# Scores on row tiles of 64 rows, q copied once, layer norm on ScalarE, the root's steps on GpSimd, and new orders

## The chip, the cores and the metric

The kernel runs on one core of a Trainium2 chip. Its engines are TensorE (PE; its weight loads are PEld), VectorE (DVE), ScalarE (ACT), GpSimd (POOL) and SyncE (SP), which starts most transfers. The metric is the device time of one execution in microseconds (us); lower is better.

## The reference

The input x is 8 x 256 x 128. A modulated layer norm feeds a causal attention of 8 heads of 128 (first phase), and its result a small transformer of six layers (second phase, most of the time), whose layers are, in float32:

```python
x = attn_layer(shift_tokens(x), Wqkv[i], q_scale[i], k_scale[i], Wo[i]) + x
x = ffn_layer(shift_tokens(x), ln_g[i], ln_b[i], W1[i], b1[i], W2[i], b2[i]) + x
```

`attn_layer` has 16 heads of 64. q and k are divided by their length, scaled and rotated. Each window of 32 queries sees the 64 keys of its own and the window before: scores times 8, a band mask, softmax, times v, and `@ Wo`. `ffn_layer` is a layer norm, `@ W1 + b1`, `a * gelu(gate)`, `@ W2 + b2`. `shift_tokens` moves half of the features one token on.

## The kernel before, in words

The second phase works on chunks: chunk c is one batch entry, 256 tokens in two tiles of 128. Eight chunks make a layer, and two chunks a pair (p); the feed-forward part runs once per pair, on four tiles. Every engine runs a program written out by hand: `pair_pe`, `pair_act`, `pair_dve` and `pair_pool` list what an engine does in one pair, and `stream` repeats them 24 times, with `remainder` for the last two pairs' rests. A pair's program holds the projections and the attention of chunks c = 2p and c + 1, the rest of chunk c - 1, the shift and statistics of the feed-forward part of pair p - 1 and the matmuls of that of pair p - 2. So the order on each engine is fixed. Semaphores (`wait_ge`, `then_inc`) tie the engines together, and the eight banks of PSUM, given out by the tables at the top (`PROJ_BANK`, `SCORE_BANK`, ...), decide what must be free before a matmul may write.

One chunk goes this way. POOL copies x (`xt_copy`), PE turns and shifts it (`xt_turn`), ACT and DVE split it into a high and a low part. Twelve products of 128x512 (`proj`, three matmuls each) give q, k and v for two groups of eight heads. ACT squares, DVE sums squares and multiplies by cosine and sine, POOL adds (`rotate_add`). `norm_step` computes one over the root of the squares' sums for the whole chunk in nine small steps on DVE. POOL multiplies by it (`normalise`), PE turns the result (`turn`), and ACT copies it (`turn_copy`).

The copies of q write a block diagonal: qd holds, for each pair of heads and each window, 64 columns, of which the upper 64 rows fill one half and the lower 64 rows the other, the rest being zero. One matmul with all 128 rows so gives two heads' scores for a window:

```python
i = e.matmul(o[64 * (w % 2):64 * (w % 2) + 64, lo:lo + 64],
             qd[g][:, 2 * s + p2, w, :],
             kT[g][:, 2 * s + p2, WIN * w:WIN * w + 2 * WIN], ...)
```

A unit (u, four per chunk) is a mask matmul that fills a bank and 16 such matmuls. Even and odd windows write the lower and the upper 64 partitions, which are different column tiles of the array. DVE takes the maximum (`row_max`) and subtracts it (`less_max`), ACT takes the exponential, DVE sums and inverts, POOL multiplies (`soft_norm`), PE turns the weights (`turn_p`), ACT copies them into a block diagonal pt (`copy_p`), and PE multiplies with v (`values`, eight matmuls on column tiles of 64 for each pair of heads). ACT copies the result, PE applies Wo, DVE adds to x. Since `vs`, v shifted by 32 tokens, crosses partitions, SP makes it by transfers.

The feed-forward part: PE shifts (line 1289), DVE takes mean and variance, POOL the inverse root (lines 320 and 322), DVE normalises (`l_norm`, line 1337), POOL adds b2 to x (`l_bias`, line 1351), PE turns, ACT scales, PE makes six products, ACT takes Gelu, DVE multiplies, PE applies W2, and DVE adds to x (`m_add`).

## Time and profile before

| | us |
|---|---|
| median of 3 runs | 1964.57 (1964.4 to 1967.45) |
| the profiled execution, its own time | 1965.16 |
| its span | 1963.4 |
| PE busy | 1874.6 (95%), 21027 records |
| PE weight loads | 1510.2 (77%) |
| DVE busy | 1643.9 (84%) |
| ACT busy | 1390.9 (71%) |
| POOL busy | 1378.3 (70%) |

The shares are means over both phases. The second phase begins near 272 us. A busy PE is not PE at its peak: matmuls are pipelined and their ends are modelled, so the pace of work is read from the starts of neighbouring records. A float32 matmul leaves two records, one with bfloat16 operands or the split parts (`xsh`, `w_high` and so on) one, a turn one.

### The profile page before, as it was taken

What the parts mean: (1) busy time and instruction counts of PE and PEld (TensorE: products, weight loads), DVE (VectorE), ACT (ScalarE), POOL (GpSimd) and SP (SyncE); (2) the same over time, 40 slices, a digit from 0 to 9 for tenths busy, and PEclk for the clock granted to TensorE, in tenths of its full rate; (3) what the DMA queues carried; (4) which work ended last, traced back from release to release, by engine and by line L of the source; (5) the groups of instructions that cost most, each with busy time, mean ns of one, the idle gap of its engine ahead of it and who ended that gap; (6) DMA issues with size and microseconds to landing.
All of it is one profiled execution on the core that took longest, in us unless ns stands there. A gap on an engine that the chain in (4) does not pass through costs nothing. (4 is left out here: it accounts for less than half of the span.)

```text
span 1963.4 us, 54531 instructions
## 1 busy us (share of the span) xinstructions
PE 1874.6 (95%) x21027; PEld 1510.2 (77%) x21027; DVE 1643.9 (84%) x3362; ACT 1390.9 (71%) x2676; POOL 1378.3 (70%) x1394
## 2 busy tenths in 40 slices
PE   7999868999999999999999999999999999999996
PEld 5888747778777877887787788778778877877874
DVE  5887757898898888889888988988898898889873
ACT  4777736776777677777767777777777677677762
POOL 4777757776877677777768767777776687676661
PEclk8999989999999999999999999999999999999998
DMA  4000011110111111110101211011111101110100
GB/s 133 2 1 2 1 45 42 34 36 21 52 45 49 31 30 30 55 50 23 49 21 30 65 33 50 21 39 56 44 28 40 30 21 39 32 51 20 38 22 22
DMA packets 46293, 70.32 MB, mean 36 GB/s; under 512 B 15567, under 2 KB 29781, under 8 KB 46037
## 3 DMA queue, kind: packets, MB, share of 16 engines
q1 hardware_dynamic: 44564, 64.73, 11.3%
q8 instruction: 170, 2.79, 0.6%
q10 hardware_dynamic: 1472, 2.10, 0.3%
q14 instruction: 87, 0.70, 0.1%
HBM read 21.72 MB, written 1.05 MB: 12 GB/s over the span
## 5 line engine op out<-in xcount | busy, mean ns | idle before, releaser
L1094 POOL TENSOR_TENSOR ra<-ra,rb 128x512 f32<-128x512 f32 x384 | 487.6, 1282 | 70.1 <-DVE rb L1090 68.3
L1132 POOL TENSOR_TENSOR qn<-ra,rs 128x512 f32<-128x512 f32 x384 | 394.2, 1049 | 53.7 <-DVE rs L1125 53.7
L1206 POOL TENSOR_TENSOR pr<-pr,rl 128x512 f32<-128x512 f32 x192 | 200.4, 1044 | 268.2 <-DVE rl L1200 268.2
L1069 DVE TENSOR_REDUCE ss<-sq 128x8 f32<-128x512 f32 x384 | 259.5, 676 | 16.8 <-ACT sq L1058 11.6
L1196 DVE TENSOR_REDUCE sm<-pr 128x8 f32<-128x512 f32 x192 | 130.4, 679 | 13.9 <-ACT pr L1192 13.9
L1192 ACT ACTIVATE pr<-dif 128x512 f32<-128x512 f32 x192 | 121.5, 633 | 21.9 <-PE pT L1212 13.8
L1222 ACT COPY pt<-pT 64x512 f32<-64x512 f32 x144 | 83.0, 577 | 64.8 <-PE pT L1212 64.0
L1337 DVE TENSOR_SCALAR early<-fx,fmv,frs 128x128 f32<-128x128 f32 x96 | 69.5, 783 | 43.0 <-POOL frs L322 43.0
L1240 PE MATMUL pS<-pt,vs 128*64 128x64 f32 x1536 | 101.8, 229 | 0.4 <-ACT pt L1222 0.4
L1240 PEld LDWEIGHTS pS<-pt,vs 128*64 128x64 f32 x1536 | 77.4, 137 | 29.5 <-issue 28.5
L492 POOL TENSOR_TENSOR ra<-ra,rb 128x512 f32<-128x512 f32 x64 | 81.5, 1291 | 24.9 <-DVE rb L488 24.9
L1240 PE MATMUL pS<-pt,v 128*64 128x64 f32 x1536 | 96.1, 222 | 0.0
L1260 PE MATMUL pQ<-woB,early 128*128 128x128 f32 x768 | 95.8, 278 | 0.0
L1058 ACT ACTIVATE sq<-pP 128x512 f32<-128x512 f32 x72 | 43.2, 601 | 73.4 <-PE pP L1050 71.5
L1141 PE MATMUL pP<-eye,qn 128*128 128x128 f32 x576 | 89.3, 278 | 4.8 <-ACT kT L1152 2.3
L1260 PE MATMUL pQ<-woB,oT 128*128 128x128 f32 x768 | 93.6, 275 | 0.0
L558 POOL TENSOR_TENSOR pr<-pr,rl 128x128 f32<-128x128 f32 (+1 forms) x128 | 67.1, 546 | 35.1 <-DVE rl L552 34.9
L1260 PEld LDWEIGHTS pQ<-woB,early 128*128 128x128 f32 x768 | 89.4, 192 | 2.0 <-ACT early L1392 0.5
L1260 PEld LDWEIGHTS pQ<-woB,oT 128*128 128x128 f32 x768 | 89.5, 192 | 0.0
L1169 PEld LDWEIGHTS pM<-kT,qd 128*64 128x64 f32 x2304 | 73.0, 138 | 18.5 <-issue 18.5
L1222 ACT COPY pt<-pS 64x512 f32<-64x512 f32 x96 | 55.5, 578 | 42.6 <-PE pS L1212 42.0
L1156 ACT COPY qd<-pQ 64x512 f32<-64x512 f32 x144 | 83.7, 582 | 1.7 <-PE pQ L1141 0.8
(346 smaller groups left out, 6224.6 us busy)
## 6 DMA issues: line engine op xcount, KB each, us to landing
vs<-v SPq DMA_DIRECT2D x96, 384.0 KB, 3.3
wqkvA<-in_L_ffn_Wqkv SPq DMA_DIRECT2D x18, 512.0 KB, 5.0
vs<-v SPq DMA_DIRECT2D x96, 64.0 KB, 3.0
woB<-in_L_ffn_Wo SPq DMA_DIRECT2D x6, 512.0 KB, 4.0
w<-in_L_ffn_W SPq DMA_DIRECT2D x6, 341.0 KB, 2.9
out<-x SPq DMA_DIRECT2D x4, 256.0 KB, 2.3
x<-in_L_attn_x SPq DMA_DIRECT2D x1, 768.0 KB, 8.2
w<-in_L_ffn_W SPq DMA_DIRECT2D x12, 64.0 KB
```

Of the source, the lines that this page charges most:

```text
L492: e.tensor_tensor(ra[:, j, :], ra[:, j, :], rb[:, j % 2, :], ALU.add).then_inc(a_ad.sem, 1)
L1069: e.tensor_reduce(ss[:, j, :], sq[:, j % 2, :].rearrange("p (h d) -> p h d", d=DB), AX.X, ALU.add).then_inc(b_ss.sem, 1)
L1094: e.tensor_tensor(ra[:, j, :], ra[:, j, :], rb[:, j % 2, :], ALU.add).then_inc(b_ad.sem, 1)
L1132: e.tensor_tensor(qn[:, j % 4, :].rearrange("p (h d) -> p h d", d=DB), ra[:, j, :].rearrange("p (h d) -> p h d", d=DB), rs[:, c % 2, 8 * j ...
L1141: i = e.transpose(o[:, p * P:(p + 1) * P], qn[:, j % 4, p * P:(p + 1) * P], ident)
L1156: i = e.copy(qd[g][64 * s:64 * s + 64, :, 4 * t:4 * t + 4, WIN * s:WIN * s + WIN], w[64 * s:64 * s + 64, :].rearrange("p (h w q) -> p h w ...
L1192: e.activation(pr[:, s, :], dif[:, s, :], ACT.Exp, scale=8.0).then_inc(b_ex.sem, 1)
L1196: e.tensor_reduce(sm[:, u % 2, :], groups(pr[:, u % 2, :]), AX.X, ALU.add).then_inc(b_sm.sem, 1)
L1206: e.tensor_tensor(y, y, rl[:, s, :].unsqueeze(2).to_broadcast([P, 8, 64]), ALU.mult).then_inc(b_pn.sem, 1)
L1222: i = e.copy(dst[64 * h:64 * h + 64, :, h, :], src[64 * h:64 * h + 64, :, :])
L1240: i = e.matmul(o[64 * h:64 * h + 64, t, :, par, :], (v if par else vs)[g][:, t, lo:lo + 64], pt[:, u % 2, 2 * p2 + t, par, :, WIN * h:WIN ...
L1260: i = e.matmul(o[:, t * M:(t + 1) * M], oT[c % 2][:, k, t * P:(t + 1) * P], woB[:, k, :], start=(k == 0), stop=(k == PAIRS - 1))
```

## The change

Scores are now made by group g (two per chunk) instead of by unit. q is copied once, without the block diagonal, and each matmul uses 64 rows of the array (one head) and 32 columns (one window); the two heads of a pair write two banks, four windows the four quarters of the partitions. The keys and scores are the same, but laid out otherwise, so copies into pt and the mask's table change too. The softmax works in place, with four buffers where it had two. The root of the norm keeps two steps on DVE and has ten on POOL, which computes it with two-operand steps. `l_norm` moves to ACT, for which POOL makes the bias (two steps more). `xt_copy` goes, and PE reads x itself; `l_bias` goes, and b2 becomes a row of W2, met by a row of ones in gT. The clearing of qd at the start of the second phase goes; pt is twice as large and is cleared in the first phase. All four orders and all bank tables are new. In the code the core is:

```diff
-NORM = 9
+NORM = 12
...
-        qd = [sb(f"qd{g}", [P, 4, NW, 2 * WIN]) for g in range(GROUPS)]
+        qT = [sb(f"qT{g}", [P, 4, T]) for g in range(GROUPS)]
...
-                for s in range(2):
-                    i = e.copy(qd[g][64 * s:64 * s + 64, :, 4 * t:4 * t + 4, WIN * s:WIN * s + WIN],
-                               w[64 * s:64 * s + 64, :].rearrange("p (h w q) -> p h w q", h=4, w=4))
-                i.then_inc(b_tc.sem, 1)
+            dst = kT[g][:, :, WIN + t * P:WIN + (t + 1) * P] if isk else qT[g][:, :, t * P:(t + 1) * P]
+            e.copy(dst, w.rearrange("p (h q) -> p h q", h=4)).then_inc(b_tc.sem, 1)
...
+            o = [banks[SCORE_BANK[c % 2][2 * g + h]] for h in range(2)]
+            for h in range(2):
+                e.matmul(o[h], ident16[:, :], maskB[:, :], start=True, stop=False, skip_group_check=True)
+            for k in range(4):
+                for a in range(2):
+                    lo = (2 * k + a) * 2 * WIN
+                    for j in range(4):
+                        w = 4 * (j // 2) + 2 * a + j % 2
+                        for h in range(2):
+                            r = slice(64 * h, 64 * h + 64)
+                            i = e.matmul(o[h][WIN * j:WIN * j + WIN, lo:lo + 2 * WIN],
+                                         qT[g][r, k, WIN * w:WIN * w + WIN],
+                                         kT[g][r, k, WIN * w:WIN * w + 2 * WIN],
+                                         start=False, stop=True, skip_group_check=True)
             i.then_inc(b_S.sem, 1)
...
-            if p2 == 0:
-                e.wait_ge(b_pc.sem, b_pc.at(it, u))
-            if pair == 0:
+            if k == 0:
+                e.wait_ge(b_pc.sem, b_pc.at(it, 2 * g + 1))
...
+            elif n in (2, 8):
+                e.tensor_tensor(t, y, x_, ALU.mult).then_inc(b_rs.sem, 1)
+            elif n in (3, 9):
+                e.tensor_tensor(t, t, y, ALU.mult).then_inc(b_rs.sem, 1)
             elif n == 4:
-                e.scalar_tensor_tensor(t, t, -10.0 / 3.0, t, ALU.add, ALU.mult).then_inc(b_rs.sem, 1)
+                e.tensor_scalar(p, t, -10.0 / 3.0, None, ALU.add).then_inc(b_rs.sem, 1)
...
             inverse_root(e, f_rs, it, frs[:, :], fmv[:, :, 1], fnt[:, :])
+            e.wait_ge(f_rs.sem, f_rs.at(it, 1))
+            e.tensor_tensor(fnb[:, :], fmv[:, :, 0], frs[:, :], ALU.mult).then_inc(f_rs.sem, 1)
+            e.wait_ge(f_rs.sem, f_rs.at(it, 2))
+            e.tensor_scalar(fnb[:, :], fnb[:, :], -1.0, None, ALU.mult).then_inc(f_rs.sem, 1)
...
-                i = e.tensor_scalar(fln[:, t, :], fx[:, t, :], fmv[:, t, 0:1], frs[:, t:t + 1],
-                                    ALU.subtract, ALU.mult)
+                i = e.activation(fln[:, t, :], fx[:, t, :], ACT.Identity, bias=fnb[:, t:t + 1], scale=frs[:, t:t + 1])
...
+            if n == 2:
+                k += 1
...
-            for g in range(GROUPS):
-                i = e.memset(qd[g][:, :, :, :], 0.0)
-            i.then_inc(b_z.sem, 1)
+            e.memset(gT[64:P, 2, :], 1.0)
...
+            k = FCH[2]
+            e.dma_start(w2[k:k + 1, 2, :], b2[bass.ds(l, 1), :]).then_inc(e_w2.sem, 16)
```

On PE, at the turn from one pair to the next, before (L1165 is the mask, L1169 the scores, L989 to L992 the turned x, L1141 `turn`, L1357 the feed-forward turn):

```order
L1050 MATMUL pS<-w_high,xsl 128x512
L1165 MATMUL pM<-maskB,ident 128x512
L1169 MATMUL pM<-kT,qd 64x64 x16
L1141 MATMUL pQ<-eye,qn 128x128 x4
L989 MATMUL pT<-eye,xcur 64x128 x2
L990 MATMUL pT<-eye,xcur 64x128
L991 MATMUL pT<-eye,xcur 64x128
L992 MATMUL pT<-eye,xcur 64x128
L1165 MATMUL pQ<-maskB,ident 128x512
L1169 MATMUL pQ<-kT,qd 64x64 x16
L1357 MATMUL pS<-eye,early 128x128 x4
```

On PE in the change, in the second half of a pair (its own line numbers: L1208 `turn_p`, L1158 mask, L1166 scores, L1235 `values`):

```order
L1208 MATMUL pT<-eye,sp 128x128 x4
L1208 MATMUL pS<-eye,sp 128x128 x4
L1158 MATMUL pQ<-maskB,ident 128x512 x2
L1166 MATMUL pQ<-kT,qT 32x64 x64
L1235 MATMUL pP<-pt,vs 64x2x32 x2
L1235 MATMUL pP<-pt,v 64x2x32 x2
L1235 MATMUL pP<-pt,vs 64x2x32 x2
L1235 MATMUL pP<-pt,v 64x2x32 x2
L1235 MATMUL pP<-pt,vs 64x2x32 x2
L1235 MATMUL pP<-pt,v 64x2x32 x2
```

Two units' scores stand together, both masks first, and values of a whole group follow in one run; in before, units stand apart and values come in runs of one or two pairs of heads. A row of scores before is a block of 64 query columns, now of 32.

On DVE before, the root of chunk c (L1109 to L1125) stands in one piece between the last sum of squares and the next rotation:

```order
L1004 TENSOR_TENSOR xsl<-pT,xsh 128x256
L1109 TENSOR_SCALAR sx<-ss 128x64
L1113 TENSOR_SCALAR nt<-sx 128x64
L1116 SCALAR_TENSOR_TENSOR nt<-nt,sx 128x64
L1118 SCALAR_TENSOR_TENSOR nt<-nt 128x64
L1120 SCALAR_TENSOR_TENSOR nt<-nt 128x64
L1122 SCALAR_TENSOR_TENSOR nt<-nt 128x64
L1116 SCALAR_TENSOR_TENSOR nt<-nt,sx 128x64
L1118 SCALAR_TENSOR_TENSOR nt<-nt 128x64
L1125 SCALAR_TENSOR_TENSOR rs<-nt 128x64
```

On POOL in the change the steps from the third on stand in one piece ahead of the first `normalise`:

```order
L1201 TENSOR_TENSOR sp<-sp,rl 128x512
L1105 TENSOR_TENSOR nt<-nt,sx 128x64
L1107 TENSOR_TENSOR nt<-nt 128x64
L1109 TENSOR_SCALAR nt<-nt 128x64
L1111 TENSOR_TENSOR nt<-nt 128x64
L1113 TENSOR_SCALAR nt<-nt 128x64
L1115 TENSOR_TENSOR nt<-nt 128x64
L1105 TENSOR_TENSOR nt<-nt,sx 128x64
L1107 TENSOR_TENSOR nt<-nt 128x64
L1117 TENSOR_SCALAR nt<-nt 128x64
L1120 TENSOR_TENSOR rs<-nt 128x64
L1127 TENSOR_TENSOR qn<-ra,rs 128x512 x4
```

The first two steps stay on DVE; POOL holds the other ten in a row, and whatever follows them on POOL is queued behind.

## Rows read from the trace of the kernel before

**Rows 1.** Stretches: from:to, length, busy us of PE, PEld, DVE, ACT, POOL, clock.

```profile
932.14:1000.06 67.92, 67.72 (x821) 54.64 (x817) 59.87 (x119) 50.03 (x90) 48.05 (x47) 1.00 0.13 37
1000.06:1069.99 69.93, 68.15 (x820) 54.53 (x817) 59.92 (x116) 52.60 (x95) 53.50 (x51) 1.00 0.10 28
...
sum 273.67, PE 271.30 PEld 218.43 DVE 241.11 ACT 203.29 POOL 199.83; mean PE 67.83 PEld 54.61 DVE 60.28 ACT 50.82 POOL 49.96
```

**Rows 2.** Timeline of PE (start, length, us): the shift matmul, first and 23rd pair.

```profile
385.59 0.48 PE L1289 MATMUL pQ<-xr,eye 128*128 128x256 f32 x1
...
1888.96 0.48 PE L1289 MATMUL pQ<-xr,eye 128*128 128x256 f32 x1
```

**Rows 3.** Timeline of PE: a projection, a run of values, the next projection.

```profile
1037.23 0.39 PE L1050 MATMUL pT<-w_low,xsh 128*128 128x512 f32 x1
1037.46 0.40 PE L1050 MATMUL pT<-w_high,xsl 128*128 128x512 f32 x1
1037.79 0.34 PE L1240 MATMUL pS<-pt,vs 128*64 128x64 f32 x4
1037.95 0.29 PE L1240 MATMUL pS<-pt,v 128*64 128x64 f32 x4
...
1039.59 0.29 PE L1240 MATMUL pQ<-pt,v 128*64 128x64 f32 x4
1039.81 0.50 PE L1050 MATMUL pM<-w_high,xsh 128*128 128x512 f32 x1
```

**Rows 4.** Timeline of PE: one unit of scores, its mask and what follows.

```profile
1020.98 0.38 PE L1165 MATMUL pM<-maskB,ident 128*128 128x512 bf16 x1
1021.28 1.15 PE L1169 MATMUL pM<-kT,qd 128*64 128x64 f32 x32
1022.37 0.50 PE L1050 MATMUL pP<-w_high,xsh 128*128 128x512 f32 x1
```

**Rows 5.** Timeline of PE: that unit's scores in the first 10, then 40 ns.

```profile
1021.28 0.27 PE L1169 MATMUL pM<-kT,qd 128*64 128x64 f32 x1
...
1021.28 0.28 PE L1169 MATMUL pM<-kT,qd 128*64 128x64 f32 x2
```

**Rows 6.** Timeline of PE: the turned x of one chunk.

```profile
1011.28 0.32 PE L989 MATMUL pT<-eye,xcur 128*64 128x128 f32 x1
1011.30 0.32 PE L990 MATMUL pT<-eye,xcur 128*64 128x128 f32 x1
1011.44 0.27 PE L989 MATMUL pT<-eye,xcur 128*64 128x128 f32 x1
...
1011.55 0.27 PE L989 MATMUL pT<-eye,xcur 128*64 128x128 f32 x1
```

**Rows 7.** Groups by line on ACT: count | busy us, mean ns | idle before.

```profile
L1156 ACT COPY qd<-pQ 64x512 f32<-64x512 f32 x144 | 83.7, 582 | 1.7 <-PE pQ L1141 0.8
...
L999 ACT CAST xsh<-pT 128x256 fp32r<-128x256 f32 x48 | 17.9, 374 | 35.5 <-PE pT L992 23.6 <-DVE qd L2083 11.3
```

**Rows 8.** Groups by line on DVE: layer norm, root.

```profile
L1337 DVE TENSOR_SCALAR early<-fx,fmv,frs 128x128 f32<-128x128 f32 x96 | 69.5, 783 | 43.0 <-POOL frs L322 43.0
...
L1125 DVE SCALAR_TENSOR_TENSOR rs<-nt 128x64 f32<-128x64 f32 x48 | 30.0, 625 | 1.7
L1116 DVE SCALAR_TENSOR_TENSOR nt<-nt,sx 128x64 f32<-128x64 f32 x96 | 22.2, 231 | 3.3
```

**Rows 9.** Groups by line on POOL: sum, root, copy of x, small steps.

```profile
L1094 POOL TENSOR_TENSOR ra<-ra,rb 128x512 f32<-128x512 f32 x384 | 487.6, 1282 | 70.1 <-DVE rb L1090 68.3
...
L322 POOL TENSOR_TENSOR frs<-fnt,neg_half 128x4 f32<-128x4 f32 x24 | 24.9, 1037 | 2.0
L981 POOL COPY xcur<-xr 128x256 f32<-128x256 f32 x48 | 21.4, 445 | 45.1 <-PE pT L992 44.6 <-POOLq L313 0.5
...
L647 POOL TENSOR_TENSOR xr<-early 128x256 f32<-128x256 f32 x8 | 5.9, 740 | 1.4 <-POOL early L643 1.4
...
L320 POOL TENSOR_SCALAR fnt<-fmv 128x4 f32<-128x4 f32 x24 | 5.5, 229 | 14.5 <-DVE fmv L1324 14.5
```

More of the change, by code:

```diff
@@ L443, in masks @@
             e.tensor_copy(maskB[:, :], mask_f[:, 1, :]).then_inc(e_set.sem, 1)
+            for n in range(1, 2 * GROUPS):
+                e.memset(pt[:, n // 2, n % 2, :, :, :], 0.0)
         def a_low(e, b):
@@ L1238, in values @@
                     for h in range(2):
[L1239 to L1242 removed]
+                        f = k * P + 64 * h
+                        i = e.matmul(o[64 * h:64 * h + 64, t, :, par, :], (v if par else vs)[g][:, t, f:f + 64],
+                                     pt[:, g, h, 4 * k + 2 * t + par, :, :],
+                                     start=(k % 2 == 0 and t == 0 and par == 0), stop=True, skip_group_check=True)
             i.then_inc(b_pv.sem, 1)
@@ new lines, in pair_pe @@
+            if on(p):
+                e.wait_ge(b_xs.sem, b_xs.at(l * B + c, 0))
+            if on(p - 1):
+                turn(e, l, c - 1, 5)
+                e.wait_ge(b_pc.sem, b_pc.at(l * B + c - 2, 2))
+            if on(p):
+                proj(e, l, c, 1)
+            if on(p - 2):
+                e.wait_ge(f_xs.sem, f_xs.at(l * FP + p - 2, 0))
+            if on(p):
+                proj(e, l, c, 2)
+            if on(p - 1):
+                e.wait_ge(b_tc.sem, b_tc.at(l * B + c - 1, 4))
@@ new lines, in pair_dve @@
+            if on(p - 2):
+                m_add(e, l, p - 2)
+            if on(p - 1):
+                out_add(e, l, c - 1)
+            if on(p):
+                rotate_cos(e, l, c + 1, 7)
+                row_max(e, l, c, 2)
+                less_max(e, l, c, 2)
+                row_max(e, l, c, 3)
+                less_max(e, l, c, 3)
+                rotate_sin(e, l, c + 1, 7)
+            if on(p) and last(p):
+                scaled_rope(e, l + 1)
+            if on(p):
+                row_sum(e, l, c, 2)
+                row_inverse(e, l, c, 2)
+                row_sum(e, l, c, 3)
+                row_inverse(e, l, c, 3)
@@ new lines, in pair_dve, with pair_pool @@
+            if on(p - 1):
+                l_stats(e, l, p - 1)
+            if on(p):
+                row_max(e, l, c + 1, 0)
+                less_max(e, l, c + 1, 0)
+            if on(p - 1):
+                l_moments(e, l, p - 1)
+        def pair_pool(e, l, p, on):
+            c = 2 * p
+            if on(p - 1):
+                rotate_add(e, l, c - 1, 6)
+            if on(p - 1) and last(p - 1):
+                split_low(e, l + (p - 1) // FP + 1, 1, 2)
+            if on(p - 1):
+                normalise(e, l, c - 1, 5)
+                normalise(e, l, c - 1, 6)
+                rotate_add(e, l, c - 1, 7)
+                normalise(e, l, c - 1, 7)
+            if on(p - 2):
+                l_root(e, l, p - 2)
+            if on(p - 1):
+                soft_norm(e, l, c - 1, 0)
+            if on(p):
+                rotate_add(e, l, c, 0)
+                rotate_add(e, l, c, 1)
+            if on(p - 1):
+                soft_norm(e, l, c - 1, 1)
+            if on(p):
+                rotate_add(e, l, c, 2)
+                rotate_add(e, l, c, 3)
+                rotate_add(e, l, c, 4)
+                rotate_add(e, l, c, 5)
+            if on(p - 1):
+                soft_norm(e, l, c - 1, 2)
+                soft_norm(e, l, c - 1, 3)
+            if on(p):
+                rotate_add(e, l, c, 6)
@@ new lines, in pair_pool @@
+            if on(p) and last(p):
+                split_low(e, l + 1, 0, 0)
+            if on(p):
+                normalise(e, l, c, 3)
+            if on(p) and last(p):
+                split_low(e, l + 1, 0, 1)
+            if on(p):
+                rotate_add(e, l, c + 1, 1)
+                normalise(e, l, c, 4)
+                rotate_add(e, l, c + 1, 2)
+            if on(p) and last(p):
+                split_low(e, l + 1, 0, 2)
+            if on(p):
+                rotate_add(e, l, c + 1, 3)
+                normalise(e, l, c, 5)
+                normalise(e, l, c, 6)
+                rotate_add(e, l, c + 1, 4)
+                normalise(e, l, c, 7)
+                rotate_add(e, l, c + 1, 5)
@@ L1902, in pair_dve @@
+            if on(p) and last(p):
+                split_low(e, l + 1, 1, 0)
+            if on(p):
+                soft_norm(e, l, c, 0)
+            if on(p) and last(p):
+                split_low(e, l + 1, 1, 1)
+            if on(p):
+                soft_norm(e, l, c, 1)
                 norm_step(e, l, c + 1, 2)
```

852 lines of the change are left out of this document (350 added, 502 removed).

## The prediction

> **What bounds the kernel now.** I read the stretches first. One turn of the main loop, a pair of chunks, takes 67.92 us, and 69.93 at a layer's start [rows 1]; each row gives the engines' busy time in it. PE is busy 67.72 of 67.92 us, DVE 59.87, ACT 50.03, POOL 48.05; the sum row's means over four pairs are PE 67.83, DVE 60.28, ACT 50.82, POOL 49.96. So PE stands still for 0.2 us per pair, and nothing else is near. The first and last start of the shift matmul of line 1289 confirm the pace: 1888.96 less 385.59 over 22 pairs is 68.34 us [rows 2]. The granted clock of these stretches is 1.00, which is 2.4 GHz. A gain must therefore come out of PE's own work, and it counts almost in full until another engine needs as long.
>
> Next, where PE loses time without working: the single starts in its timeline. In a run of values [rows 3], four records (a float32 matmul leaves two) take 0.117 us, so 0.0293 each. But 0.33 us pass from the start of the projection's last matmul to the first of the run, where its like takes 0.23; the run's first four take 0.16; and the next projection starts 0.10 late. A run of matmuls on column tiles of 64 thus costs 0.10 + 0.045 + 0.10 = 0.24 us beside its work. A unit of scores says the same [rows 4]: its mask takes 0.30 where 512 columns take 0.23, and 32 records take 1.09 where 32 x 0.0293 is 0.94; 0.22 in all.
>
> **The change, PE, boundaries.** By the order, a pair of before has 19 such runs (8 units of scores, 11 of values or turned x), 19 x 0.24 = 4.56 us. The change has 8: four groups of scores and four runs of values, one of them with both turned x. At two places values follow scores at once, which saves one change of 0.10 each if going from one tile shape to another costs what going from the full array does: 8 x 0.24 - 0.20 = 1.72. Gain 2.84 us per pair.
>
> **PE, the scores themselves.** Before: 8 units x 32 x 0.0293 = 7.5 us. The change has 4 groups x 64 matmuls x 2 = 512 records of half the rows, on eight tiles (two of 64 rows, four of 32 columns each). The trace has no row tile, so this is bounded. Lower end: each tile goes at its own pace, two records side by side in 0.0585 us, and all eight overlap: 64 rounds x 0.0585 = 3.74 us. Upper end: eight tiles are no better than two, 512 x 0.0293 = 15.0 us. I choose by how two tiles behave. Of a unit's scores the first record alone spans 0.27 us, the first two together 0.28 [rows 5]: the second starts 0.01 after the first. In the turned x [rows 6] line 990, later in the program, starts 0.02 after the first record of 989 and ahead of 989's others, and 989 keeps its 0.11 per record. So PE starts whatever has a free tile and a second tile costs the first nothing. Eight starts at 7 to 10 ns fill 0.06 to 0.08 us, about a tile's own 0.0585. I take 0.07: 64 x 0.07 = 4.5 us, a gain of 3.0 per pair.
>
> The Trainium skill speaks against this: TensorEngine Tiling, Performance Considerations (Instruction Overhead), says that each matmul carries some 60 cycles whatever its size, and that a dimension already small should give no tiling factor. At 2.4 GHz that is an estimate of 25 ns, so 12.8 us for the 512 records, which is the first rival below with that page's price. The 0.01 us between two starts speaks against such a floor across tiles; no row here shows it with eight. The Trainium skill's TensorE: Matmul & The Clock Gate, Part 3 (The mechanism), has tiles starting about 4 ns apart; by that the 3.74 us would hold.
>
> Masks (8 per pair in both), projections, turns, values and the output matmuls keep their number and shape. The 86th row of the second layer adds no column, so I cost it at nothing.
>
> **ACT.** 8 of 16 copies of q go, at 0.582 us [rows 7]: 4.65 us per pair. Four normalisations of 128x128 come; a cast of 256 columns takes 0.374, so at most that and at least its half; I take 0.35, 1.4 us. ACT falls to about 47.6, and this lies beside PE's work. At the start of the stream ACT also stops waiting for the clearing of qd (11.3 us, most of it the barrier); the two clearings leave the way there, some 2 us once.
>
> **DVE.** The layer norm's four instructions go, 4 x 0.783, and of the root six of at most 0.231 and one of 0.625 per chunk [rows 8]: 3.13 + 2 x 2.01 = 7.2 us. DVE falls from 60.3 to 53.1, and its wait for POOL's root (43.0 us over the run) goes too.
>
> **POOL.** Ten small steps per chunk come. POOL's two-operand work takes 0.740 us for 256 columns and 1.282 for 512 [rows 9], so 0.33 for 64 on that line; with one operand the nearest is 0.229 for 4 columns, say 0.28. A step that needs the one before waits 0.083 (2.0 us in 24). 7 x 0.33 + 3 x 0.28 + 10 x 0.083 = 4.0 us, 8.0 per pair; the layer norm's two further steps 0.6. Away go the two copies of x, 0.9, and the bias, 1.28. POOL: 49.96 + 8.6 - 2.2 = 56.4. Bounds: at 0.23 a step 54.6, at 0.74 64.8. These steps lie beside PE's work as long as POOL stays under PE's pace; if not, see the third rival. SP swaps one small transfer per layer for another, and asks for W1 and W2 one transfer of v earlier; v's transfer behind that wait is needed only by the values at the pair's end, so I cost it at nothing; if it came late, PE would wait there once per layer.
>
> **Sum.** PE per pair: 2.84 + 3.0 = 5.84 us. What is late next is POOL, at 56.4 of 62.1 (91%, now 74%) and in program order, and DVE at 86%; I keep back 0.4 us per pair, twice what PE stands still now. 5.44 x 23 (the first of 24 pairs lacks its predecessors, and PE waits there anyway) = 125, and 2 at the start: 127. The profiled execution took 1965.16 us, span 1963.4; less 127 is 1838. The median of 1964.57 is 0.6 lower, which I leave.
>
> **Rivals.** First, slower: eight tiles start no faster than two. At 0.0293 per record the scores rise by 7.5 and the boundaries give 2.84: 4.66 x 24 = 112, 2077 us. The point from which it decides is (7.5 + 2.84) / 512 = 20 ns per record. For it: no run of the trace goes faster than 29 ns per record. Against: that is also the pace of two tiles at 58 ns each, which explains it without a limit. By the 60 cycles of the Trainium skill's TensorEngine Tiling, Performance Considerations, the scores would rise by 5.3, and the time, as an estimate, be 1965 + 24 x (5.3 - 2.84) = 2024.
>
> Second, half: only the row halves or only the columns overlap, four at a time. The scores stay at 7.5, and 2.84 - 0.4 is left: 1965 - 56 - 2 = 1907. For it: rows show tiles of different columns only.
>
> Third, POOL becomes the bound: with 0.74 a step it needs 64.8, and about 66 with its waits; 2 x 23 less, 1917. For it: POOL waited 18 us per pair, but in order, behind DVE. Against: its 4-column step took 0.229.
>
> Fourth, the change doesn't give what it should: a group's two units are now handed to DVE at once, so the first comes one unit later, 1.39 us at four places, 5.6 per pair. If the new order hides none, that eats the 5.84: about 1960. Against: DVE has 9 us free at the new pace.
>
> **Chances.** Forecast 0.47 (its own range 1800 to 1890: lower end 24 x (2.84 + 3.76) + 2 = 160 off; upper end 2 us per pair of new waits). Half 0.13, POOL 0.08, handing over 0.08, slow starts 0.24. About 0.2%, 4 us, is what a measurement can tell here: faster 0.47 + 0.13 + 0.08 + 0.02 = 0.70, same 0.05, slower 0.25. The range runs from 1800 to 2025: about half of the slow case lies beyond it, and 0.05 below.
>
> **What would show it.** Right: a group's 128 records span about 1.1 us; some 8 runs per pair; the shift matmuls 62 to 63 us apart; POOL's small steps near 0.3 us and POOL at about 90% of a pair; PE still busiest. Wrong: records 20 ns or more apart through a group (first rival), 15 ns (second), PE idle after POOL's normalisation (third) or DVE idle before the row maximum (fourth).

## The result, and the profile after

The changed kernel takes 1956.8 us (median of 20 runs, 1945.37 to 1965.78); the kernel before takes 1965.16 (20 runs, 1963.75 to 1967.45). The ratio is 0.9958, with a 95% interval of 0.9946 to 0.997: 0.42% faster. Forecast were 1838 us. The range held the time and the sign is right, but of a gain of 127 us there are 8. One thing stands out before any profile is read: the kernel before scatters by 3.7 us over 20 runs, the changed one by 20. The profiled execution is its slowest (1965.78 us, span 1964.0); what the two traces show is where time goes, not the difference of the medians.

Of the page of the changed kernel, part 1 (busy us, share of the span, instructions), two lines of part 2 (tenths in 40 slices) and one of part 3 (DMA queue, kind: packets, MB, share):

```profile
PE 1779.8 (91%) x27171; PEld 1460.4 (74%) x27171; DVE 1468.1 (75%) x2932; ACT 1297.2 (66%) x2580; POOL 1495.1 (76%) x1850
...
PE   6999867899899999899999899998999999999985
...
PEclk9999988999999999999999999999999999999998
...
q8 instruction: 217, 3.56, 0.7%
```

The same line of the kernel before:

```profile
q8 instruction: 170, 2.79, 0.6%
```

PE is no longer full: slices of 8 stand all over the stream. And the queue that brings instructions moved 217 packets of 16 KB instead of 170. That was on the page of before and I had not read it.

The stretches, one pair of chunks each, answer to [rows 1] (columns: the stretch and its length, busy time and count of PE, PEld, DVE, ACT, POOL, PEclk, DMA share, GB/s):

```profile
945.12:1012.04 66.92, 62.52 (x1074) 51.33 (x1073) 53.34 (x104) 46.23 (x86) 52.81 (x65) 1.00 0.10 30
...
1080.55:1154.13 73.58, 65.30 (x1074) 53.47 (x1073) 53.73 (x103) 46.76 (x87) 55.37 (x68) 0.95 0.19 58
1154.13:1217.85 63.72, 62.26 (x1075) 51.42 (x1074) 50.98 (x100) 46.17 (x86) 51.88 (x65) 1.00 0.15 39
```

PE's work did fall almost to what was forecast: 62.3 us in a pair without many holes, where it was 67.8 and 62.0 was forecast. But pairs now last anything from 62.4 to 73.6 us (mean 67.91 over 22 pairs, by the first starts of the shift matmul as in [rows 2]), where before the plain ones were alike to 0.1 us. What PE's work gave came back as PE standing still. The waits name where (engine, tile and line that waited, for what: us in all, times, longest us):

```profile
PEld pQ L1166 <- issue: 60.0, 85, 3.0
...
PE pQ L1166 <- issue: 27.0, 13, 2.9
...
PEld pO L1166 <- issue: 15.9, 9, 3.3
PE pO L1166 <- issue: 13.2, 7, 3.2
```

L1166 is the matmul of the scores, and "issue" means that no semaphore explains the wait. Two groups of scores show it, the first whole, the second with a hole (weight loads in the timeline: start, us, engine, line, operands, count, idle time before):

```profile
949.84 1.32 PEld L1166 LDWEIGHTS pQ<-kT,qT 64*32 64x32 f32 x128 [0.42 <-issue]
...
1222.54 1.17 PEld L1166 LDWEIGHTS pQ<-kT,qT 64*32 64x32 f32 x111 [0.42 <-issue]
1226.73 0.19 PEld L1166 LDWEIGHTS pQ<-kT,qT 64*32 64x32 f32 x17 [3.02 <-issue]
```

The first is the forecast come true: 128 loads and matmuls in 1.3 us. In the second, 111 are through in 1.17 us, then nothing for 3.02 us, then the last 17. No wait stands inside a group in the program. 22 of the 96 groups (four in each of 24 pairs) have such a hole of 1.5 to 3.4 us. Further holes stand in the values that follow two of a pair's four groups. Each of these ends 1.2 to 1.7 us after a packet of the instruction queue has landed. For the hole of 3.02 us, this is the queue's one packet between 1224.3 and 1225.5 us (queue, kind: packets, MB, share):

```profile
q8 instruction: 1, 0.02, 4.8%
```

From here on, a "late block" is a gap of over 0.7 us between the starts of two neighbouring records of PE that ends in this way. Counted over the 22 pairs, the kernel before has none, the changed kernel 40, together 70 us.

A long hole costs more than itself. Around that of 3.4 us at 1106.2, in slices of 2 us:

```profile
1106.00:1108.00 2.00, 0.44 (x45) 0.27 (x26) 0.95 (x2) 0.68 (x2) 1.08 (x1) 1.00 0.09 18
1108.00:1110.00 2.00, 0.39 (x32) 0.39 (x33) 0.00 (x0) 0.00 (x0) 0.00 (x0) 0.69 0.00 0
1110.00:1112.00 2.00, 2.00 (x44) 1.73 (x28) 1.36 (x3) 0.36 (x1) 0.00 (x0) 0.50 0.04 8
1112.00:1114.00 2.00, 2.00 (x25) 1.35 (x25) 1.81 (x4) 1.50 (x4) 0.70 (x1) 0.50 0.00 0
1114.00:1116.00 2.00, 2.00 (x48) 1.99 (x44) 1.90 (x4) 0.56 (x2) 1.50 (x2) 0.61 0.00 0
```

While PE stands, the granted clock falls to 0.50, that is 1.2 GHz, and stays there for some 5 us of full work after the hole. This is why the pair 1080.55:1154.13 has 65.30 us of PE work and a clock of 0.95, and its neighbour 62.26 at 1.00. Over the whole run the clock is 0.970, before 0.987.

### The profile page after: what moved, and what is told of

Its sections match the earlier page's. It is cut to its first block and busy times, and to the rows that moved or that the text cites. A ratio compares the mean times of both kernels' runs of the same rounds, so it can differ in the third digit from the quotient of the medians.

```text
span 1964.0 us, 66385 instructions
## 1 busy us (share of the span) xinstructions
PE 1779.8 (91%) x27171; PEld 1460.4 (74%) x27171; DVE 1468.1 (75%) x2932; ACT 1297.2 (66%) x2580; POOL 1495.1 (76%) x1850
## 5 line engine op out<-in xcount | busy, mean ns | idle before, releaser
L1201 POOL TENSOR_TENSOR sp<-sp,rl 128x512 f32<-128x512 f32 x192 | 199.9, 1043 | 54.4 <-DVE rl L1196 40.4
L1177 DVE TENSOR_REDUCE mx<-pQ 128x8 f32<-128x512 f32 x120 | 81.9, 683 | 108.1 <-PE pQ L1166 97.8
L1192 DVE TENSOR_REDUCE sm<-sp 128x8 f32<-128x512 f32 x192 | 128.5, 669 | 35.6 <-ACT sp L1188 32.5
L1166 PEld LDWEIGHTS pQ<-kT,qT 64*32 64x32 f32 x7680 | 98.0, 108 | 60.0 <-issue 60.0
L1166 PE MATMUL pQ<-kT,qT 64*32 64x64 f32 x7680 | 112.6, 231 | 27.0 <-issue 27.0
L1188 ACT ACTIVATE sp<-sp 128x512 f32<-128x512 f32 x192 | 121.7, 635 | 18.8 <-DVE sp L1183 18.5
L1255 PE MATMUL pO<-woB,oT 128*128 128x128 f32 x768 | 96.0, 278 | 0.9 <-ACT oT L1245 0.9
L1255 PEld LDWEIGHTS pO<-woB,oT 128*128 128x128 f32 x768 | 89.4, 192 | 5.0 <-issue 5.0
L1166 PE MATMUL pO<-kT,qT 64*32 64x64 f32 x3072 | 73.6, 226 | 13.2 <-issue 13.2
L1183 DVE TENSOR_TENSOR sp<-pQ,mx 128x512 f32<-128x512 f32 x120 | 82.5, 687 | 2.5
L1073 DVE TENSOR_TENSOR ra<-pQ,rope 128x512 f32<-128x512 f32 x120 | 81.8, 681 | 2.2 <-POOL qn L1127 2.2
```

What stands on the lines that cost most here:

```text
L1166: i = e.matmul(o[h][WIN * j:WIN * j + WIN, lo:lo + 2 * WIN], qT[g][r, k, WIN * w:WIN * w + WIN], kT[g][r, k, WIN * w:WIN * w + 2 * WIN], s ...
L1177: e.tensor_reduce(mx[:, u, :], groups(banks[SCORE_BANK[c % 2][u]]), AX.X, ALU.max).then_inc(b_mx.sem, 1)
L1183: e.tensor_tensor(groups(sp[:, u, :]), groups(banks[SCORE_BANK[c % 2][u]]), mx[:, u, :].unsqueeze(2).to_broadcast([P, 8, 64]), ALU.subtrac ...
L1188: e.activation(sp[:, u, :], sp[:, u, :], ACT.Exp, scale=8.0).then_inc(b_ex.sem, 1)
L1192: e.tensor_reduce(sm[:, u, :], groups(sp[:, u, :]), AX.X, ALU.add).then_inc(b_sm.sem, 1)
L1201: e.tensor_tensor(y, y, rl[:, u, :].unsqueeze(2).to_broadcast([P, 8, 64]), ALU.mult).then_inc(b_pn.sem, 1)
```

## The experiments

Theory A: PE eats a group of scores (260 instructions) and the values behind it faster than instructions come in blocks of 256, and waits for the next block. Theory B: the pace is set elsewhere (whole groups handed to DVE, POOL's longer chain), and the holes stand where PE would have waited anyway.

All sixteen in one table. "Late blocks" is the count and sum over 22 pairs as defined above; "pair" is the mean of 22 pairs; the ratio is to the kernel before. half_records, two_tiles and no_shift_dma leave out or mix part of the products, as their expectations say; the others compute the whole result.

| kernel | us | ratio (95%) | late blocks | pair |
|---|---|---|---|---|
| changed | 1956.8 | 0.9958 (0.9946, 0.997) | 40, 70 us | 67.9 |
| half_records | 1870.36 | 0.951 (0.9497, 0.9523) | 8, 10 | 64.0 |
| two_tiles | 1913.02 | 0.9732 (0.9719, 0.9745) | 2, 2 | 65.7 |
| split_groups | 1992.55 | 1.0134 (1.012, 1.0147) | 22, 29 | 69.1 |
| early_zero | 1955.59 | 0.9947 (0.9934, 0.9961) | 42, 70 | 67.7 |
| pad | 1951.86 | 0.9929 (0.9909, 0.995) | 42, 67 | 67.4 |
| split3 | 1970.01 | 1.0022 (1.0007, 1.0038) | 37, 59 | 67.9 |
| split_root | 2109.66 | 1.0737 (1.0719, 1.0755) | 13, 16 | 74.0 |
| two_right | 1983.18 | 1.0091 (1.0076, 1.0106) | 1, 2 | 68.8 |
| aligned | 1938.22 | 0.9864 (0.9848, 0.9881) | 3, 3 | 66.4 |
| aligned_off | 1937.02 | 0.9853 (0.983, 0.9875) | 6, 6 | 66.4 |
| aligned_best | 1925.47 | 0.9798 (0.9784, 0.9813) | 3, 4 | 66.1 |
| thin | 1909.91 | 0.972 (0.9704, 0.9737) | 3, 4 | 65.2 |
| thin_off | 1907.3 | 0.9704 (0.969, 0.9719) | 6, 8 | 65.2 |
| thin_best | 1896.74 | 0.9652 (0.9638, 0.9667) | 4, 5 | 64.9 |
| no_shift_dma | 1935.43 | 0.9856 (0.9836, 0.9875) | 41, 59 | 66.5 |
| drift | 1947.99 | 0.9914 (0.9899, 0.9929) | 36, 48 | 67.0 |

### Is it the number of instructions? half_records, two_tiles

```diff
-                for a in range(2):
-                    lo = (2 * k + a) * 2 * WIN
+                lo = 2 * k * 2 * WIN
+                for a in range(1):
...
-                            i = e.matmul(o[h][WIN * j:WIN * j + WIN, lo:lo + 2 * WIN],
+                            i = e.matmul(o[h][WIN * j:WIN * j + WIN, lo:lo + 4 * WIN],
```

> The changed kernel, with a score group of half as many instructions: 32 products with 128 moving columns each instead of 64 products with 64 (64 records and 64 weight loads a group instead of 128 and 128, as many columns in all, on the same eight tiles). Half of the windows' products are left out and the others go past their band, so the output isn't the reference's. Theory A (TensorE runs out of instructions: a score group and the values behind it are eaten faster than blocks of 256 instructions arrive, and a group waits for the next block): no hole of over 0.9 us is left inside a score group (22 of 96 in the changed kernel, 48 us), pairs come down to 62 to 64 us and the time to 1850 to 1890 us. Theory B (the pace of a pair is set by handing whole groups to VectorE, or by GpSimd's longer chain, and the holes stand where TensorE would have waited anyway): the time stays at 1945 to 1966 us, with the wait under another name.

1870.36 us, as theory A said; no late block is left in a group of scores, eight of up to 1.7 us in the values. The same groups are handed over to DVE as in the changed kernel, so theory B falls. Not all of the 86 us are holes, since PE also has some 1.5 us less work in a plain pair (60.8 instead of 62.3); the next kernel is free of that. A plain pair and a layer's first:

```profile
904.62:966.61 61.99, 60.77 (x819) 49.34 (x817) 51.77 (x102) 46.01 (x86) 53.00 (x66) 1.00 0.11 32
966.61:1034.51 67.90, 63.30 (x818) 50.38 (x817) 55.88 (x102) 48.64 (x91) 59.07 (x71) 0.97 0.10 29
```

The plain pair is the forecast pace. The layer's first pair is 5.9 us longer, where before it was 2.0 longer [rows 1]: a second, smaller miss.

two_tiles goes the other way, back to 128 rows and two tiles, 64 records a group:

```diff
+                for w in range(NW):
+                    lo, a = (k % 2) * 256 + (w // 2) * 64, 64 * (w % 2)
+                    i = e.matmul(o[k // 2][a:a + 64, lo:lo + 64],
+                                 qT[g][:, k, 64 * (w // 2):64 * (w // 2) + 64],
+                                 kT[g][:, k, WIN * w:WIN * w + 2 * WIN],
...
```

> The changed kernel with the row tiles alone undone: scores on two tiles of 128 rows and 64 columns again (64 records a group instead of 128), in whole groups, all else as changed. The products add both heads' rows here, so the output isn't the reference's. Theory A (instructions come too late behind 260 instructions eaten in under 2 us): the holes in score groups go, but a group's records take about 2.2 us instead of 1.27; pairs at 64 to 66.5 us and 1895 to 1945 us, below the changed kernel although TensorE has more to do. Theory B (another chain sets the pace): within 0.5% of the changed kernel, or slower by what TensorE has more to do (up to 2.4 us x 23 = 55 us, 1955 to 2015 us).

1913.02 us, theory A's place. Here more work is less time: PE has 64.0 us a pair instead of 62.3, and works through all of it:

```profile
921.02:985.36 64.34, 64.00 (x819) 53.52 (x816) 51.83 (x101) 46.12 (x86) 53.12 (x66) 1.00 0.11 31
```

It also prices the other terms. With the scores on two tiles as before, the rest of the change brings a plain pair from 67.92 to 64.33 us. The row tiles themselves are worth 0.6 us a group (median from first to last record, mask included: 2.42 us here, 1.82 in the changed kernel), 2.4 a pair.

### Which instruction? pad

64 small products, 128 instructions, in the warm-up at 2 us:

```diff
+            for n in range(64):
+                e.matmul(banks[n % 6][:, 0:8], zero16[:, 0:P], zero16[:, 0:8], start=True, stop=True)
```

> The changed kernel with 64 small products (128 instructions of TensorE, 8 columns each) added to its warm-up at 2 us, where it waits for the first loads until about 8 us. No work of the stream changes; only the place of every later instruction in the sequence moves by 128. Theory A (a hole is a wait for the next block of 256 instructions): the holes stay at the same counts of records from the program's start (one remainder by about 250), so in the code they lie 128 records earlier, other groups have them, and the time stays within the changed kernel's scatter, 1945 to 1970 us. Theory B (a hole belongs to a place of the kernel, a hand-over or a bank): the same groups have holes at the same records of the group as in the changed kernel.

1951.86 us, within the scatter. The holes moved. Of the 22 groups with a hole in the changed kernel and the 18 here, not one is the same. I numbered PE's instructions in the program: a float32 product is four (two loads, two matmuls), a transpose or a single-pass product two, a wait that stands alone one. The loads and matmuls so counted are 54342, as many as the page's records (2 x 27171). The first record behind a hole of over 0.9 us in scores or values then has the number 194 by 256 in 40 of 42 cases (one more has 195), and in 35 of 37 with pad (one more has 196), where the code under that number is another. I know of nothing else in the kernel with a period of 256 instructions.

Whether a hole opens depends on how many records of a group (loads and matmuls) lie ahead of that place, and on which group it is. In the traces of the changed kernel, pad and early_zero together, from the second pair on, the group that closes a pair (the third) never has one of over 0.7 us in it or behind it at 127 to 160 records, and always one of over 2 us at 162 to 240. The first group has none below 237 records, so the share of scores in a block doesn't decide alone.

### Spreading the scores: split_groups, split3, split_root

```diff
-                scores(e, l, c, 0)
+                scores(e, l, c, 0, (0, 1))
                 e.wait_ge(b_tc.sem, b_tc.at(l * B + c, 2))
                 proj(e, l, c + 1, 7)
+                scores(e, l, c, 0, (2, 3))
```

> The changed kernel, with each score group's 128 records in two halves and another step between them (a projection in three of the four groups of a pair, the layer norm's turn in the fourth), so that a block of instructions lasts longer; the same instructions in all, four more tile runs a pair (4 x 0.24 us). Theory A (instructions come too late): the holes in score groups get fewer and shorter, from 48 us to under 25 us, and the time comes to 1890 to 1940 us, the 22 us of the added tile runs paid. Theory B (another chain sets the pace, the holes are cover): the same time as the changed kernel or up to 25 us more, 1950 to 1990 us.

Late blocks halved, as expected, and the time rose by 36 us. The wait that took their place was on no list of mine. Projections 10 and 11, which had been moved between the halves, had covered the turn of the probabilities (L1210 here):

```profile
L1210 PE MATMUL pS<-eye,sp 128*128 128x128 f32 x384 | 59.8, 278 | 29.5 <-POOL sp L1203 17.4 <-ACT v L1052 12.1
```

Leaving those two in place and splitting two groups only:

> As split_groups, but only the two groups whose separator stands behind them anyway are split (the first group of an even image by the projection behind it, the second group of an odd image by the layer norm's turn); projections 10 and 11 stay where the changed kernel has them. Theory A with a cost (in split_groups the holes fell from 44 to 22 us, and the 35 us of waits of the turn of the probabilities for GpSimd came from projections 10 and 11, which had covered them): those waits go, the holes of the two split groups get rarer, 1930 to 1958 us. Rival (splitting a group itself costs, by its tile runs and by what follows late): 1965 to 1985 us.

Theory A's range missed, and the rival's holds it: 1970.01 us, late blocks 37 instead of 40 and 59 us instead of 70, with the same 67.9 us a pair. Two split groups gain nothing. Then split_groups with the root's steps taken off POOL:

> split_groups with ten steps of the root taken from GpSimd and put on VectorE behind the two that are there (the same twelve operations of 64 columns). GpSimd has some 6 us less to do in a pair, VectorE some 2 to 3 us more. Theory A with a cost (the turn of the probabilities waited for GpSimd's chain of root, normalising and softmax, once projections 10 and 11 no longer covered it): its waits fall from 35 us to under 12 us, and the time from 1992 to 1925 to 1965 us. Rival (that chain is not what the turn waits for, or VectorE becomes late): 1975 to 2000 us.

The worst miss: 2109.66 us. DVE needs 100 us more (1570.9 busy against 1470.4), 0.21 us a step, and PE waits for DVE: a projection (L1038) for the product behind Gelu, the masks (L1159) for the two additions to x:

```profile
PE pS L1038 <- DVE early L1392: 47.6, 22, 2.2
PE pQ L1159 <- DVE xr L1265: 41.5, 18, 2.4
PE pQ L1159 <- DVE xr L1412: 17.1, 5, 3.4
```

So in this order the root is worth having on POOL; order, banks and engines were fitted to each other. A step moved by hand pays elsewhere.

### The start, and the scores of before in full: early_zero, two_right

> The changed kernel with the three clears of pt (0.91 us each on VectorE, 21.9 to 24.9 us, behind the mask casts) moved to the start of VectorE's program, where it is idle from 3.3 to 9.4 us. Theory A2 (these clears push the whole first attention back: it starts 5.3 us later than in the kernel before, the stream 5.4 us later): 3 to 6 us less than the changed kernel, 1950 to 1954 us median. Rival (the start of the first attention is bound elsewhere): no difference to the changed kernel, 1955 to 1959 us.

In the changed kernel three clears of pt stand behind the mask casts, ahead of the first attention's rotations (timeline of DVE):

```profile
21.88 0.91 DVE L438 MEMSET pt<- 128x1024 f32 x1 [0.16 <-issue]
22.95 0.91 DVE L438 MEMSET pt<- 128x1024 f32 x1 [0.16 <-issue]
24.03 0.91 DVE L438 MEMSET pt<- 128x1024 f32 x1 [0.16 <-issue]
```

With them moved, the stream's first matmul starts at 271.0 us instead of 277.7 (before: 272.3). So the clears did push the start back. The time does not show it: the median is 1.2 us lower, in the rival's range, and the scatter does not let me call that a gain. The late blocks of the 22 pairs are as many as before.

> The whole computation: the changed kernel's order with the scores of the kernel before (q spread into blocks of 64 columns, two tiles of 128 rows), the clears at the start of VectorE's program, and the six subtractions of a layer's end that split its projection weights moved from GpSimd to VectorE. In two_tiles the first pair of a layer takes 68.9 us and the others 64.3 to 65.7; GpSimd has 6 x 1.28 us more there. Theory A: what is left to gain at a layer's start is GpSimd's, so those pairs come to 65 to 66.5 us, and with the earlier start the time to 1880 to 1905 us. Rival (a layer's start waits for something else, and q's four copies more cost as much as the clears give): 1905 to 1925 us.

A miss, 1983.18 us. The layer's first pairs gained as expected (71.0 against 67.8 us for a plain one, 3.2 longer where two_tiles has 4.6), but the plain pair went from 64.3 to 67.8. The four more copies of q in a chunk each take as long with half the rows:

```profile
L1152 ACT COPY qd<-pP 64x512 f32<-64x512 f32 x144 | 84.0, 583 | 2.3 <-PE pP L1137 1.5
...
L1148 ACT COPY kT<-pQ 128x512 f32<-128x512 f32 x72 | 42.2, 587 | 1.8
```

ACT has 113 us more to do (1410.9 against 1297.4), and PE waits for its copies. I had put the saved copies [rows 7] beside PE's work; in this order they would not have stayed there. That it alone makes the 3.5 us a pair was not separated from the other edits.

### Holding the place: aligned, aligned_off, thin, thin_off, drift

A pair has 2191 instructions on PE, 15 more than 8.5 blocks, so the place drifts through the groups. 113 added instructions, each holding two waits for a semaphore long past (hence `2 * n`), make it 2304 = 9 x 256:

```diff
+        def idle(e, n):
+            for _ in range(2 * n):
+                e.wait_ge(a_z.sem, a_z.at(0))
...
+                idle(e, 12)
                 proj(e, l, c + 1, 10)
+                idle(e, 11)
```

> The changed kernel with 113 instructions more in TensorE's program for each pair that only wait for a semaphore long past (108 in a layer's first pair), laid between projections, so that a pair has 9 x 256 = 2304 instructions instead of 2191, and 41 more ahead of the stream. Nothing is computed otherwise. In the traces of the changed kernel, of pad and of early_zero every hole stands at one instruction number by 256 (194), and whether it opens depends on how many records of a group lie ahead of that place: never at 144 to 161 records for the two groups of a pair that have values behind them, at 24 to 40 for the group at the start of the next pair, at 10 to 235 for the first. The added waits hold the four groups at 85, 150, 150 and 31 in every pair. Theory A: no hole of over 0.9 us in a score group from the third pair on, under 10 us in all (70 in the changed kernel), pairs of 62 to 65 us and 1865 to 1905 us. Theory B (holes are cover for another chain, or the added waits cost what they save): 1935 to 1970 us.

The late blocks are gone, 70 us to 3, and all pairs of one kind are alike again. But the gain is 19 us, which is theory B's range, by its second half: the added waits cost most of what they save. PE stands at the heaps (waits of aligned):

```profile
PE pQ L1136 <- issue: 12.4, 24, 0.5
...
PE pS L1208 <- issue: 9.8, 23, 0.4
```

> aligned without the 41 waits ahead of the stream, and nothing else: the four groups of every pair then stand at 126, 191, 191 and 72 records ahead of the place. By the traces so far that opens a hole of 2.0 to 2.6 us in the third group of every pair (the one whose values close the pair) and none in the other three. Theory A: 21 to 23 holes, 45 to 60 us of them, all in that group; 45 to 80 us more than aligned. Theory B (the place of a hole isn't the cause of the time): the same time as aligned within 0.5%.

A miss for theory A's detail: the same time, and three gaps of 0.8 to 1.0 us at a place where 21 to 23 holes of 2.0 to 2.6 us were due. So I laid the waits thinly, two or three between the matmuls of a projection:

```diff
                 i = e.matmul(o, x_[:, c % 2, t * P:(t + 1) * P], w[:, kind, g * CH:(g + 1) * CH],
                              start=(k == 0), stop=(k == 2))
+                if k < 2:
+                    idle(e, gaps[k])
```

> As aligned, with the 113 added waits of a pair laid two or three at a time between the matmuls of the projections and seven by seven at the layer norm's shift, instead of in heaps of 7 to 12 between steps; 47 ahead of the stream. The groups stand at 73, 138, 158 and 29 records ahead of the place. In aligned the gaps at the four heaps between the second and the third group come to 1.9 us a pair. Theory A (the holes cost their 70 us and some more through the clock; aligned gave most of it back through its own waits): no hole of over 0.9 us in a score group from the third pair on, pairs of 62.4 to 64 us but for a layer's first, 1880 to 1912 us. Theory B (without holes the pace is set by another chain near 65 us a pair, and aligned's waits are cover): 1930 to 1942 us, as aligned.

1909.91 us, in the range: 47 us less than the changed kernel by instructions that do nothing. A plain pair and a layer's first:

```profile
923.68:987.23 63.55, 62.10 (x1070) 51.29 (x1073) 51.42 (x100) 46.23 (x86) 52.76 (x66) 1.00 0.11 32
987.23:1056.32 69.09, 63.87 (x1071) 52.40 (x1074) 55.73 (x102) 48.48 (x91) 58.96 (x70) 0.98 0.10 29
```

> thin without the 47 waits ahead of the stream, and nothing else: the groups stand at 120, 185, 205 and 76 records ahead of the place; by the changed kernel's traces that opens 2.2 to 2.8 us in the third group of every pair and nothing in the others. (aligned_off showed no such holes; there the heaps of waits right ahead of that group made TensorE eat its instructions more slowly, which these do less.) Theory A: 18 to 23 holes there, 35 to 60 us, and 35 to 70 us more than thin. Theory A' (any waits among the instructions slow the eating enough): few holes and the same time as thin within 0.5%.

The time of A', and few holes: five of 1.0 to 1.8 us in the third group, where 18 to 23 with 35 to 60 us were due. These five stand in the pairs in which the block starts to arrive 3.2 to 3.5 us after PE entered the block ahead of it; in the other 18 it starts after 1.0 to 2.2 us. In the changed kernel, with the same 205 records ahead, it started after 5.4. Either the waits slow the eating, or the whole number of blocks is what counts. 68 waits instead of 113, no whole number, are to tell these apart:

> As thin, with 68 added waits a pair instead of 113 (26 between the second and the third group as there): a pair has 2259 instructions, no multiple of 256, and the place at which blocks meet moves by 45 instructions from pair to pair through all positions in the groups, as it moves in the changed kernel. thin_off had no holes at a position where the changed kernel has one of over 2 us. Theory A' (what takes the holes away is that the added waits slow the eating of instructions): under 15 us of holes, 1900 to 1915 us. Theory A (what takes them away is the multiple of 256, which brings blocks in at one beat with the pairs): 30 to 60 us of holes, 1930 to 1955 us.

1947.99 us and 48 us of late blocks: fewer added instructions, 38 us more than thin. All but one of 28 holes of over 0.9 us in its groups and values are at 194 or 195 by 256 again. So both seem to count. With the 68 waits alone 48 of the 70 us are left: between the second and the third group drift has as many as thin, and the third group has no hole at 167 to 189 records and 1.4 to 1.8 us at 212 to 248, where the changed kernel always had over 2 us. The 48 us go only with the whole number of blocks, or with the 45 further waits that make it up, which no run separates. In thin_off the blocks mostly start to arrive in time; why they do so in step and not when the place drifts, I don't know.

### Late by more than 2 us: no_shift_dma

```diff
-            e.dma_start(vs[g][WIN:P, :, :], v[g][0:P - WIN, :, :]).then_inc(b_vs[g].sem, 16)
+            e.dma_start(vs[g][WIN:WIN + 1, :, :], v[g][0:1, :, :]).then_inc(b_vs[g].sem, 16)
```

> The changed kernel with the copies of v shifted by a window (384 KB and 64 KB by DMA, four pairs of them a pair of images) cut down to one row each; vs is cleared at the start instead, so the values of even windows are left out of the result. Instructions and order are otherwise the changed kernel's. In its trace the block of instructions that a hole of over 2 us waits for starts to arrive 2.4 to 6.9 us after TensorE entered the block ahead of it, where 1.0 us is usual, and in most of these a burst of some 160 DMA packets runs up to that moment. Theory A with a queue (the instructions wait behind these transfers): holes of over 2 us fall from 13 to 3 or fewer, the holes together from 70 us to 35 to 50 us, and the time to 1920 to 1945 us. Rival (the block is asked for late by the program itself, the transfers only stand there): the same holes, 1945 to 1966 us.

Between the two: holes of over 2 us fell from 13 to 7 (expected 3 or fewer), late blocks from 70 to 59 us, the time by 21. These transfers are part of what makes a block late, and not all of it. What else does stays open, and it is no small matter: of the changed kernel's 40 late blocks, 24 with 34 us start to arrive within 2 us after PE entered the block ahead, but 16 with 37 us only after 2.2 to 8.2 us. For these, speed of eating alone does not explain the wait.

### The version that beats both: aligned_best, thin_best

> aligned with the clears of pt at the start of VectorE's program (early_zero) and with the six subtractions that split a layer's projection weights moved from GpSimd to VectorE. The first pair of a layer takes 5 to 6 us more than the others in half_records, where GpSimd has 6 x 1.28 us more to do. Theory A: 3 to 6 us from the start and 1 to 4 us at each of five layer starts, together 8 to 25 us below aligned. Rival (the start is hidden, and VectorE becomes late by what GpSimd gives): within 5 us of aligned.

> thin with the clears of pt at the start of VectorE's program and the six subtractions of a layer's end on VectorE. aligned_best was 12.7 us below aligned, its layer starts 68.8 instead of 70.5 us. Expected by that: 10 to 16 us below thin, 1866 to 1900 us. Rival (with shorter pairs VectorE is late at a layer's start): within 5 us of thin.

Both as expected, 12.7 and 13.2 us below aligned and thin. thin_best computes all that the reference does in 1896.74 us, 0.9652 (0.9638 to 0.9667) of the kernel before and 60 us less than the changed kernel. Its layer's first pair, to be held against thin's above:

```profile
979.18:1046.70 67.52, 63.37 (x1071) 51.22 (x1073) 56.45 (x107) 49.05 (x91) 54.10 (x66) 1.00 0.10 30
```

POOL has 54.10 instead of 58.96 us and the pair is 1.6 shorter; it is still 4 longer than a plain one, so something else is late there too.

## Why the prediction was wrong, step by step

**Boundaries and order: right in kind, a little low.** Forecast gain 2.84 us a pair; two_tiles, which has them without the row tiles, gained 3.6 in a plain pair, so this term was 0.8 too low.

**The scores: right in kind, a little short.** Forecast 4.5 us a pair, from 0.07 us for eight starts (8.75 ns each); measured 4 x 1.27 = 5.1 in groups without a hole, 10 ns a start on average (mostly 6 to 7 among the first 32 records, slower behind them). The gain is 2.4 instead of 3.0. The first two rivals fall with it: no floor of 20 or 15 ns a record. By the 60 cycles a matmul of the Trainium skill's TensorEngine Tiling, Performance Considerations (Instruction Overhead), a group would take an estimated 3.2 us; the trace has 1.3, so across tiles the measurement decides against it.

**ACT, DVE, POOL: right in size.** Forecast 47.6, 53.1 and 56.4 us a pair; measured as means of 22 pairs 46.9, 52.9 and 54.8. POOL's small steps, forecast at 0.33 and 0.28 us [rows 9], take 0.32 and 0.24 to 0.38:

```profile
L1105 POOL TENSOR_TENSOR nt<-nt,sx 128x64 f32<-128x64 f32 x96 | 30.8, 320 | 29.7 <-DVE nt L1102 26.0
...
L1109 POOL TENSOR_SCALAR nt<-nt 128x64 f32<-128x64 f32 x48 | 18.0, 375 | 4.2
```

**The sum: this is the step that failed.** I kept back 0.4 us a pair, "twice what PE stands still now", and took for granted that PE, once it has less to do, does it without a break. It has twice the score instructions in two thirds of the time. 47 us of the missing 119 are the price of late blocks as far as thin shows it, and more than that, since thin's own waits cost something: most of its plain pairs take 63.6 to 64.2 us where the changed kernel's best takes 62.4, and 47 waits stand ahead of its stream. At 1.2 us in 22 pairs the former is an estimated 26 us. With the two terms below, some 105 of the 119 us are accounted for.

**The start: wrong sign.** 2 us gained, I wrote. The diff moves three clears into the first attention's way, and the stream starts 5.4 us later; then the first two pairs, which fill the loop, take 6.5 us more (first shift matmul 113 us after the stream's start before, 120 after). Some 14 us against the forecast.

**A layer's first pair: not priced.** I let it keep its 2.0 us. It takes 5 to 6 more than a plain pair wherever holes don't hide it (half_records, thin): five times 3.5, some 17 us. 1.6 us of each is POOL's, with the six subtractions of weights in a pair that has little room (thin against thin_best); the rest is open.

**The rivals.** POOL as the bound was right in this one place. Handing over whole groups, the one that ends at 1960, had the time of the result and not its cause: half_records hands over the same groups at 1870 us. None of the rivals was the mechanism that decided, and that the wide range holds the time is luck. On the page of before stood what would have named it: 170 packets of 16 KB of instructions over 1963 us, one per 11.5 us, against a planned group of 260 instructions in 1.3 us.

## What to carry to other kernels

Where a change makes instructions smaller and more, work out how many of them an engine would run per microsecond in the densest stretch, and hold it against the rate at which the instruction queue brings them; the mean over the run says nothing. In this kernel that explains about half of the lost time; the other half stood at blocks that started to arrive late. A gain on the busiest engine is a gain only while that engine is fed, and "issue" waits without a semaphore that move through the code from turn to turn, along with a time that scatters more than before, are its sign. If it happens, try to make a turn of the loop a whole number of blocks by waits hidden between long instructions: it cost 113 instructions a pair here and gave 2.4%, at the few places of the blocks that were tried.

## What the runs showed of the hardware that I had not expected

Instructions reach PE in blocks of 256, 16 KB a packet. In the changed kernel a block starts to arrive 1.07 us (median) after the first record of the block ahead of it has started, takes 0.98 us, and its first record starts no sooner than 1.19 us after it has landed. So even then a block run in less than some 3.2 us leads to a wait, and a group of scores takes 1.3. The Trainium skill's Runtime: NRT & Kernel Launch, Instruction fetch mechanics, has the 16 KiB blocks of 256, which the remainder of 194 bears out, and calls the crossing of a block's end mostly hidden. In the kernel before it was; here 40 of some 190 blocks were late, with gaps of 0.9 to 3.4 us.

Eight tiles take a new record every 10 ns on average, each lasting 0.22 to 0.24 us, so some 23 are under way at once.

A wait for a semaphore long past is not free on PE: in a heap one follows the other after 0.106 us, and heaps of 11 or 12 lengthen the step between PE's records by 0.6 to 0.7 us, some 55 ns each, as part is hidden behind work under way; laid by two or three between matmuls of 0.23 us, 113 of them lengthen a plain pair by some 1.2 us (63.6 against the changed kernel's best of 62.4), some 10 ns each.
